# Values projected per pair of heads, and one more block of the down projection in f16 parts

### What does this kernel compute?

```
x: (4, 1024, 128) f32; 16 heads of 64; hidden 384
n = layernorm(x)
q, k, v = n wq, n wk, n wv                    # per head, 64 wide
w = softmax(causal(q k^T / 8));  a = concat(w v) wo^T
x = x + layernorm(a)
h = silu(n2 wg) * (n2 wu), n2 = layernorm(x)  # int weights / 127
out = x + layernorm(h wd^T)
```

### What does the change do?

Values are made per pair of heads: a bank now holds four key tiles by 128 columns (twelve matmuls of 128 columns), and the buffer of values has four places of two heads. The opening makes two values banks, those of heads 0 and 1; every even head from 2 to 14 makes the two banks of its own pair. In the down projection block (0,2) is computed as f16 parts, like (0,0) and (0,1), with its high part made by ScalarE and its low part by GpSimd, and block (1,0) is taken ahead of it.

```diff
@@ -130,7 +130,7 @@
 K_BUFS = 3
 
 
-V_BUFS, V_HEADS = 2, 4
+V_BUFS, V_HEADS = 4, 2
 S_LEAD = 8
 M_LEAD = 2
 
@@ -146,7 +146,7 @@
     + misc_items(("kd", 1, 1), ("qd", 1, 0)) + [("s", 0, 2), ("s", 0, 3)] + misc_items(("k", 1, 0)) + [("s", 0, 4)]
     + misc_items(("k", 1, 1), ("m", 0, 0)) + [("s", 1, 0)] + misc_items(("q", 1, 0)) + [("st", 0, 0), ("s", 1, 1)]
     + [("st", 0, 1), ("s", 1, 2)] + misc_items(("v", 0, 1)) + [("st", 0, 2), ("s", 1, 3)] + misc_items(("v", 0, 0))
-    + [("st", 0, 3), ("s", 1, 4)] + misc_items(("v", 0, 2), ("m", 1, 0)) + [("st", 0, 4)] + misc_items(("v", 0, 3))
+    + [("st", 0, 3), ("s", 1, 4)] + misc_items(("m", 1, 0)) + [("st", 0, 4)]
 )
 
 SECOND_ROW = misc_items(("m", 1, 0))
@@ -158,7 +158,7 @@
     misc_items(("x", 0, 0), ("x", 1, 0), ("kd", 0, 0), ("kd", 0, 1)) + [("copy_k", 0, 0), ("copy_q", 0, 0)]
     + [("s", 0, c) for c in range(NM)] + misc_items(("qd", 0, 0), ("m", 0, 0)) + [("s", 1, 0)]
     + misc_items(("k", 1, 0)) + [("s", 1, 1)] + misc_items(("k", 1, 1)) + [("s", 1, 2)] + misc_items(("q", 1, 0))
-    + [("s", 1, 3), ("s", 1, 4)] + misc_items(("v", 0, 1), ("m", 1, 0), ("v", 0, 0), ("v", 0, 2), ("v", 0, 3))
+    + [("s", 1, 3), ("s", 1, 4)] + misc_items(("v", 0, 1), ("m", 1, 0), ("v", 0, 0))
     + misc_items(("kd", 1, 0), ("kd", 1, 1), ("qd", 1, 0))
     + [("st", 0, j) for j in range(NS)]
 )
@@ -186,9 +186,8 @@
 
     at = {}
     for h in range(1, HEADS):
-        if h % 2 == 0 and h + 2 < HEADS:
-            g, q = divmod(h + 2, 4)
-            at[h, 0], at[h, 1] = ("v", g, q), ("v", g, q + 1)
+        if h % 2 == 0:
+            at[h, 0], at[h, 1] = ("v", h // 2, 0), ("v", h // 2, 1)
         elif h == 1:
             at[h, 0], at[h, 1], at[h, 2] = ("k", 2, 0), ("k", 2, 1), ("q", 2, 0)
         elif h % 2 == 1 and (h + 3) // 2 < PAIRS:
@@ -230,7 +229,7 @@
 
 
 
-FIRST_BANKS = [0, 1, 2, 3, 4, 5, 0, 1, 5, 0, 3, 1, 5, 4, 0, 1, 5]
+FIRST_BANKS = [0, 1, 2, 3, 4, 5, 0, 1, 5, 0, 3, 1, 5, 4, 0]
 BANK = FIRST_BANKS + [n % 2 for n in range(len(FIRST_BANKS), len(MISC) - 1)] + [2]
 
 
@@ -433,7 +432,7 @@
             if kind == "q":
                 return (q_hi[:, u % 2, :], q_lo[:, u % 2, :]), SCALE["q"]
             if kind == "v":
-                rows = slice(half * 2 * V_HEADS, (half + 1) * 2 * V_HEADS)
+                rows = slice(half * 4 * V_HEADS, (half + 1) * 4 * V_HEADS)
                 return (v_ext[:, u % V_BUFS, rows, HEAD:2 * HEAD], v_ext[:, u % V_BUFS, rows, 0:HEAD]), 1.0
             cols = slice(half * TOK, (half + 1) * TOK) if u == PAIRS - 1 else slice(0, ROWS)
             return (oT_hi[:, u % 2, cols], oT_lo[:, u % 2, cols]), 1.0
@@ -655,9 +654,8 @@
                     if half == 0 or (kind, u, half) == ("v", 0, 1):
                         if twice or (w, u) == (2, 0):
                             pe.wait_ge(w_first_lo, FIRST_WEIGHTS.index(w) + 1)
-                        for pair in (2 * u, 2 * u + 1) if w == 2 else (u,):
-                            if pair > 0 and not twice:
-                                pe.wait_ge(w_lo_done, weights_place(w, pair))
+                        if u > 0 and not twice:
+                            pe.wait_ge(w_lo_done, weights_place(w, u))
                     group = misc_at("x", 0 if (kind, half) == ("kd", 0) else 1, 0)
                     if twice and u == 0:
                         pe.wait_ge(misc_hi, group + 1)
@@ -674,13 +672,12 @@
                         last = product3_low_last(bank.rearrange("p (t c) -> p t c", c=GROUP), w2,
                                                  (xT_hi[:, :, 0:GROUP], xT_lo[:, :, 0:GROUP]), wait_x_low)
                     else:
-                        w2 = [t[:, w, 2 * u:2 * u + 2, :].rearrange("p u c -> p (u c)") for t in (w_hi, w_lo)]
-                        for c in range(2):
-                            t = half * 2 + c
+                        for c in range(4):
+                            t = half * 4 + c
                             if t == 0 and u == 0:
                                 pe.wait_ge(xv_made, 2)
                             x2 = (xT_hi[:, t, :], xT_lo[:, t, :]) if t else (xv_hi[:, :], xv_lo[:, :])
-                            last = product3(bank[:, c * 2 * P:(c + 1) * 2 * P], x2, w2)
+                            last = product3(bank[:, c * P:(c + 1) * P], x2, w2)
                 last.then_inc(misc_filled, 1)
 
             def max_scores(h, c):
@@ -750,8 +747,8 @@
 
                 for j in ((0, 1), (2, 3), (4,), ())[i]:
                     wait_lo(pe, h, j)
-                if h % V_HEADS == 0:
-                    task = ("v", h // V_HEADS, i)
+                if h % V_HEADS == 0 and i % 2 == 0:
+                    task = ("v", h // V_HEADS, i // 2)
                     pe.wait_ge(misc_lo, lo_count(misc_at(*task)))
                 if i == 0:
                     if h == 0:
@@ -894,16 +891,19 @@
                     mm(z_tok(0)[c], h_hi[:, 0, hb, c * P:(c + 1) * P], fT[:, 2, hb * P:(hb + 1) * P], start=(hb == 0), stop=False)
                 pe.wait_ge(h_lo_by_pool, hb + 1)
                 for c in range(2):
-                    mm(z_tok(0)[c], h_lo[:, 0, hb, c * P:(c + 1) * P], fT[:, 2, hb * P:(hb + 1) * P], start=False, stop=False)
-
-            def down_whole(m, hb):
-
-                pe.wait_ge(h_done, m * HB + hb + 1)
+                    last = mm(z_tok(0)[c], h_lo[:, 0, hb, c * P:(c + 1) * P], fT[:, 2, hb * P:(hb + 1) * P],
+                              start=False, stop=(hb == HB - 1))
+                if hb == HB - 1:
+                    last.then_inc(z_ready, 1)
+
+            def down_whole(hb):
+
+                pe.wait_ge(h_done, HB + hb + 1)
                 pe.wait_ge(f_whole_made, 1)
                 for c in range(2):
-                    last = mm(z_tok(m)[c], h_f[:, m, hb, c * P:(c + 1) * P], f_whole[:, hb * P:(hb + 1) * P],
+                    last = mm(z_tok(1)[c], h_f[:, 1, hb, c * P:(c + 1) * P], f_whole[:, hb * P:(hb + 1) * P],
                               start=(hb == 0), stop=(hb == HB - 1))
-                    if hb == HB - 1 and (m == 1 or c == 1):
+                    if hb == HB - 1:
                         last.then_inc(z_ready, 1)
 
             def keep_warm(n):
@@ -924,10 +924,10 @@
             gate_up(1, 2)
             down_parts(0)
             down_parts(1)
-            down_whole(0, 2)
-            down_whole(1, 0)
-            down_whole(1, 1)
-            down_whole(1, 2)
+            down_whole(0)
+            down_parts(2)
+            down_whole(1)
+            down_whole(2)
 
         @block.scalar
         def _(act):
@@ -1038,6 +1038,7 @@
             silu(0, 2)
             h_high(0, 1)
             silu(1, 0)
+            h_high(0, 2)
             silu(1, 1)
             silu(1, 2)
             x1_whole(0)
@@ -1443,6 +1444,7 @@
             make_rstd(5, 2)
             h_low(0)
             h_low(1)
+            h_low(2)
             make_rstd(6, 2)
             make_rstd(7, 2)
```

### What did one profiled run look like?

One profiled execution on the slowest core, in us unless ns is written; L12 is line 12 of the kernel. 1 busy time (PEld: TensorE's weight loads), 2 busy tenths in 40 slices (PEclk: granted clock), 3 DMA queues, 4 the chain that ended last, 5 costly groups with the idle time before them and its releaser, 6 DMA issues.

```text
span 152.0 us, 5295 instructions; the slowest of 8 cores (150.5 to 152.0 us)
## 1 busy us (share of the span) xinstructions
PE 142.2 (94%) x1969; PEld 106.4 (70%) x1969; DVE 128.1 (84%) x335; ACT 121.3 (80%) x262; POOL 114.2 (75%) x158
## 2 busy tenths in 40 slices
PE   6999898899799999999999999999999999999970
PEld 2353466487668886888688868977897788974660
DVE  2788999998879897989898989898899867779783
ACT  3158889888789997998899799979997999850671
POOL 0568999899769999999899999967798873005332
PEclk9999999999999999999999999999999999999996
DMA  5889867599966871884097028604930000000001
GB/s 129 182 171 188 197 149 176 137 204 244 190 132 141 197 169 37 182 182 91 18 215 158 2 54 188 146 0 91 215 87 2 4 4 0 4 0 0 4 0 69
DMA packets 12857, 16.56 MB, mean 109 GB/s; under 512 B 1760, under 2 KB 8416, under 8 KB 12832
## 3 DMA queue, kind: packets, MB, share of 16 engines
q1 hardware_dynamic: 12688, 16.16, 48.3%
q10 hardware_dynamic: 144, 0.07, 0.2%
HBM read 5.60 MB, written 0.26 MB: 39 GB/s over the span
## 4 chain that ended last, share of the span: by engine, by line
PE 68%; DVE 8%; ACT 8%; DMA 7%; issue 4%; POOL 2%; SPq 1%; POOLq 1%; DVEq 0%; ACTq 0%
PE st_ps L742 8%; PE st_ps L744 6%; PE s_ps L714 6%; PE o_ps L778 5%; PE o_ps L774 5%; PE o_ps L775 5%; PE s_ps L716 4%; DMA qs_all<-q_hi 4%; PE o_ps L912 4%; DMA x_sb<-xk 3%; ACT p_f L982 3%; PE misc_ps L598 3%; PE misc_ps L614 3%; PE misc_ps L612 3%; PE misc_ps L611 3%
## 5 line engine op out<-in xcount | busy, mean ns | idle before, releaser
L1382 POOL TENSOR_TENSOR p_lo<-p_f,p_hi 128x448 f16<-128x448 f32 (+1 forms) x73 | 76.2, 1066 | 10.1 <-ACT p_hi L985 9.8
L1138 DVE TENSOR_REDUCE part_max<-s_ps 128x1 f32<-128x512 f32 (+1 forms) x80 | 53.9, 684 | 2.0 <-PE s_ps L714 0.8
L982 ACT ACTIVATE p_f<-st_ps 128x448 f32<-128x448 f32 (+1 forms) x80 | 46.5, 582 | 8.3 <-PE st_ps L745 7.9
L985 ACT ACTIVATE p_hi<-st_ps 128x448 f16<-128x448 f32 (+1 forms) x80 | 46.8, 585 | 0.0
L742 PE MATMUL st_ps<-qs_all,ks_all 128*128 128x512 f16 (+7 forms) x128 | 32.9, 285 | 0.6 <-ACT p_hi L985 0.2
L775 PE MATMUL o_ps<-v_ext,p_hi 128*128 128x64 f16 x300 | 33.0, 193 | 0.0
L774 PE MATMUL o_ps<-v_ext,p_hi 128*128 128x65 f16 x300 | 32.9, 192 | 0.0
L778 PE MATMUL o_ps<-v_ext,p_lo 128*128 128x65 f16 x300 | 29.9, 194 | 0.0
L744 PE MATMUL st_ps<-qs_all,ks_all 65*128 65x448 f16 (+6 forms) x112 | 29.1, 274 | 0.0
L774 PEld LDWEIGHTS o_ps<-v_ext,p_hi 128*128 128x128 f16 x300 | 27.8, 98 | 1.7
L775 PEld LDWEIGHTS o_ps<-v_ext,p_hi 128*128 128x128 f16 x300 | 26.1, 97 | 2.2
(11 more groups left out here) (218 smaller groups left out, 317.6 us busy)
## 6 DMA issues: line engine op xcount, KB each, us to landing
ks_all<-k_hi SPq DMA_DIRECT2D x14, 256.0 KB, 3.3
qs_all<-q_hi SPq DMA_DIRECT2D x14, 192.0 KB, 3.3
ks_all<-k_lo SPq DMA_DIRECT2D x14, 128.0 KB, 3.2
qs_all<-aux_q SPq DMA_DIRECT2D x3, 384.0 KB, 6.2
qs_all<-q_hi SPq DMA_DIRECT2D x14, 64.0 KB, 2.9
qs_all<-q_lo SPq DMA_DIRECT2D x14, 64.0 KB, 2.9
ks_all<-aux_k SPq DMA_DIRECT2D x3, 256.0 KB, 8.9
x_sb<-xk SPq DMA_DIRECT2D x2, 256.0 KB, 4.1
```

The costliest lines, as they stand in the source:

```text
L982: nc.scalar.activation(p_f[:, j, 0:SLOT_WIDTH[j]], scored, ACT.Exp)
L985: nc.scalar.activation(slot_part(p_hi, h, j), scored, ACT.Exp).then_inc(exp_done, 1)
L1138: nc.vector.tensor_reduce(part_max[:, h % 2, cols], s_ps[:, n % 2, 0:len(parts) * keys].rearrange("p (i k) -> p i k", k=keys), AX_X, ALU.m ...
L1382: gp.tensor_tensor(slot_part(p_lo, h, j), p_f[:, j, 0:SLOT_WIDTH[j]], slot_part(p_hi, h, j), ALU.subtract).then_inc(lo_done["pool"], 1)
```

### What were the times without the change?

| what | value |
|---|---|
| time, median of 3 runs | 154.05 us (153.87 to 154.16) |
| profiled execution, its own time | 153.82 us |
| its span, slowest core (3) | 152.0 us |
| TensorE / VectorE / ScalarE / GpSimd busy | 142.2 / 128.1 / 121.3 / 114.2 us |
| 57.50 to 72.00 us: TensorE, ScalarE busy | 14.50, 13.03 of 14.50 us |
| 28.00 to 40.00 us: TensorE busy, DMA share | 10.37 of 12.00 us, 0.87 |
| 115.60 to 122.00 us (head 14): TensorE, VectorE, ScalarE busy | 6.11, 5.62, 6.22 of 6.40 us |

### Faster or slower?

Run time went up by 1.3%.

The changed kernel takes 155.55 us (median of 5, 155.34 to 158.49) against 153.87 us before (median of 5); the ratio is 1.013 with a 95% interval of 1.0093 to 1.0166. By the ratio it is slower by about 2 us; the two medians differ by 1.68 us, which lies inside the interval.

The account below looks back on a forecast made before the run. TensorE was taken to set the time from about 40 to 115 us, unchanged, leaving opening, head 14 and tail: 154.05 - 0.9 + 0.96 + 0 = 154.1, rounded to 154.0 us (no change), range 153.2 to 154.9.

Parts of the forecast that it names:

- The middle does not move, the columns are the same: From about 40 to 115 us TensorE sets the time; the matmul columns stay the same, so the change moves nothing.
- The opening gives 0.9 us: Opening: two values banks and their VectorE corrections go, so head 2 comes earlier; 0.9 us gain counted of 1.27 us.
- Head 14 costs 0.96 us, as each eviction delays ScalarE by 0.48 us and TensorE and VectorE have room: Head 14: two added values banks delay busy ScalarE, which ends the chain, by 0.48 us each, 0.96 us in all.
- The tail gives nothing, within 0.1 us: Down projection: third f16 block waits 0.66 us more for GpSimd, TensorE works meanwhile; no gain, within 0.1 us.
- The way to slower that was named: Opening: transfers bound by their bytes land no earlier, while head 14 pays in full: 155.0 us; chance of slower 0.34.

### Why was the prediction wrong?

The forecast was no change, 154.0 us within 153.2 to 154.9. The kernel took 155.55 us, 1.3% more than before. The main cause is the pair of values banks that moved into head 14: with these two left out the kernel took 1.0043 of the time before instead of 1.0130, 1.3 us less, as TensorE has no room there for their 1.34 us of matmuls. The gain in the opening that should have paid for them did not come.

- "The middle does not move, the columns are the same": nearly right. The new form of a bank, twice as many matmuls, is not free. In every kernel that has it, heads 4 to 13 took 65.61 us instead of 65.44: 0.17 us that the sum had at zero.
- "The opening gives 0.9 us": this step failed. VectorE did lose the two corrections. On three of the four cores that kept their clock head 2 followed head 0 after 14.86 us instead of 15.59 (first exponential to first exponential), 0.73 us earlier. But six of eight cores reached head 4 later than five of the eight cores of the kernel before, where it followed head 0 after 28.97 us; the other three were later there too. On four, TensorE, idle for 0.70 to 0.85 and 0.88 us where the banks had been, fell to 1.2 GHz for 3.4 us, and head 4 followed head 0 after 29.5 to 29.9 us; three zero matmuls in each pause removed the low clock on all cores. On two more, TensorE came earlier only to wait 0.65 and 0.88 us for the transfer of the queries, and head 4 came after 29.5 and 29.3 us. The remaining two gained 0.5 us. The time is that of the slowest core. With the two banks of head 14 left out the opening still brought no gain: 1.0043 of the time before, and 1.0020 with the pauses filled too.
- The same step took the chain of the slowest core for that of all: in the kernel before, TensorE waited for that transfer on two of eight cores only, by 1.01 and 0.19 us.
- "Head 14 costs 0.96 us, as each eviction delays ScalarE by 0.48 us and TensorE and VectorE have room": this step failed as well, and that its number lies near the measured one is luck. Each eviction did delay the next exponential by 0.48 us. But the stretch from head 14 to head 15 grew by 1.16 us, from 5.87 to 7.03 us, and with the two evictions cut to almost nothing it still grew by 0.85 us, to 6.72, with TensorE busy all of it. TensorE had no room: it was busy 5.73 of 5.87 us there; the "room" was read from a window that held head 13. The two banks put 1.34 us of matmuls into its list, filled 0.47 us of short waits, and made it wait 0.29 us more for VectorE, whose correction had waited for an eviction: 1.16 us.
- "The tail gives nothing, within 0.1 us": right. Alone, it made the kernel 1.0002 of before, and the trace from the first silu to the end 0.11 us shorter.
- The way to slower that was named, transfers that land no earlier while head 14 pays in full, 155.0 us, is what happened on two of eight cores; the clock was not thought of, and the result lay outside the range.

By the times, head 14 cost 1.3 us, the opening 0.3 us (1.0043 against 1.0021 with the banks back in their places) instead of giving 0.9 us, form and tail together 0.3 us. These are steps between the same ratios, so that they add up to the 2.0 us proves nothing. Firm among them is head 14, by the separate intervals and by the 1.16 us in the trace of every core. The last two steps are as small as their intervals: shown is that the opening gave the time nothing, not that it cost something.

### What carries over to other kernels?

Work moved from a stretch with many waits to one where an engine is full costs nearly its whole price there (here 1.34 us of matmuls against 0.47 us of waits to fill), and in the first stretch gives back only what the next wait lets through: follow the freed time to the next transfer, on every core and not on the slowest alone, before it is counted. Two engines can both look full; the one that the other waits for at the end of the stretch sets it. Here ScalarE ended head 14 by waiting for TensorE, 0.28 us before and 0.46 us after. Work that fills TensorE's pauses can also keep its clock, as it did here; ask of each bank taken out what TensorE will do in that time. Check which item a window holds (here by the width of the first exponential) before its room is used in a sum.

### What did the runs show of the hardware?

- Two pauses of TensorE, of 0.70 to 0.85 and 0.88 us, were followed by 0.5 of the clock for 3.4 us on four of eight cores, and on the other four, with the same program and the same pauses, by none. The kernel with head 14's banks left out had it on two cores, the one with cut evictions on three, both kernels with filled pauses on none. Over all executions a mean clock of 0.990 or less stood on 1 to 6 cores in each of the 17 of kernels with the pauses, and on no core in the 74 of the others. The Trainium skill ("TensorE: Matmul & The Clock Gate", What's actually happening) describes a default that is throttled and that activity releases, and two states; in the traces here too only 1.0 and 0.5 were granted.
- One longer pause alone did not bring it: on one core of the kernel with filled pauses TensorE waited 1.74 us for a DMA until 22.11 us and kept the full clock.
- Waits for the same transfer differed between the cores of one execution from none to 1.68 us.
- Twelve matmuls of 128 columns, each with weights of its own, went through in 0.67 us, 56 ns each; the six of 256 columns that they replace took 0.66 us. A change of weights in every matmul was hidden. To the nanosecond it is 0.670 against 0.655 us, so the smaller form costs 0.015 us a bank, 0.15 of the 0.17 us that heads 4 to 13 took longer with ten such banks.
